# Second layer's attention: the first groups' rows spread by selection products, the rest moved in the background, context products amid a step's scores

## What was changed

QT and KT are no longer filled ahead; only the border rows of pairs 4 and up are, by GpSimd, in the attention stage. A table `spread` of zeros and ones is made in the norm stage. For pairs 0 to 3 of batch 0, products of `spread` with the split parts write all rows of a pair at once into a PSUM bank, copied out by ScalarE (with `big` as a bias for KT) or, for four of them, by VectorE. The first 8 of 24 such jobs stand ahead of the first step; the others (moves, values, projections of batch 1) go one to a step. The other pairs still come by DMA, in 48 transfers of half as many pairs. In a step, PE's order becomes: scores of heads 0 and 1, maxima of a pair, score of head 2, small transposes, context products, score of head 3, maxima of the other pair.

```diff
 class Narrow:
+        self.spread = s.sbuf("spread", [P, 2, 2, 4, P], F16)
+        self.big = s.sbuf("big", [P, 1], F32)
...
 def norm_and_weights(core, c, ins, w):
         @block.gpsimd
         def _(pool):
-            pool.memset(w.QT[:].bitcast(F32), 0.0)
-            pool.memset(w.KT[:].bitcast(F32), float(np.array([BIG, BIG], np.float16).view(np.float32)[0]))
+            pool.memset(w.spread[:].rearrange("p j i q k -> p (j i q k)").bitcast(F32), 0.0).then_inc(cleared, 1)
+            pool.memset(w.big[:], 0.0).then_inc(cleared, 1)
...
+        @block.scalar
+        def _(act):
+            act.wait_ge(cleared, 1)
+            for part in range(2):
+                for pair in range(4):
+                    rows = c.identh[:].rearrange("r (a q d p) -> r a q d p", a=2, q=2, p=4)[:, :, 0, :, pair]\
+                                      .unsqueeze(2).broadcast_to([P, 2, 2, HD1])
+                    to = w.spread[:, 0, part, pair].rearrange("r (a s i d) -> r a s i d", a=2, i=2, d=HD1)
+                    act.copy(to[:, :, 0:2, part, :], rows)
+                    to = w.spread[:, 1, part, pair].rearrange("r (a i s d) -> r a i s d", a=2, s=2, d=HD1)
+                    act.copy(to[:, :, part, :, :], rows)
+
+        norm(block, buffers, c, 1, SA, CA)
...
 def attend_narrow(core, c, w):
+        PROJ = [(b, half, which) for b in range(B) for half in range(2) for which in (1, 0)]
+        MOVES = [(1, half, pair) for half in range(2) for pair in range(2)] + \
+                [(which, half, pair) for pair in (2, 3) for half in range(2) for which in (1, 0)]
+        JOBS = [("project", n) for n in range(4)] + [("move", n) for n in range(len(MOVES))] + \
+               [("values", n) for n in range(4)] + [("project", n) for n in range(4, 8)]
+        FIRST_JOBS = 8
...
         @block.sync
         def _(sp):
             sp.wait_ge(lo_done, 4)
-            load_rows(sp, 0, 0, w.QT, q_in)
+            load_rows(sp, 0, 1)
+            load_shift(sp, 0)
             sp.wait_ge(lo_done, 8)
-            load_rows(sp, 1, 0, w.QT, q_in)
-            load_rows(sp, 1, 1, w.KT, k_in)
-            for G in range(GROUPS):
...
+            load_rows(sp, 1, 0)
+            load_shift(sp, 1)
+            load_rows(sp, 1, 1)
+            for G in range(2, GROUPS):
+                load_shift(sp, G)
...
         @block.gpsimd
         def _(pool):
             pool.memset(V[:], 0.0).then_inc(cleared, 1)
...
+            for T, value in ((w.QT, 0.0), (w.KT, float(np.array([BIG, BIG], np.float16).view(np.float32)[0]))):
+                for a in range(2):
+                    rows = slice(ROWS * a + SHIFT_ROW, ROWS * (a + 1))
+                    pool.memset(T[rows, 4:].rearrange("p q k -> p (q k)").bitcast(F32), value).then_inc(bordered, 1)
...
         @block.tensor
+            def move(out, which, half, pair):
+
+                for part in range(2):
+                    last = pe.matmul(out, w.spread[:, which, part, pair, :],
+                                     split[:, part, which, half * BANK:(half + 1) * BANK],
+                                     start=(part == 0), stop=(part == 1))
+                return last
...
+            for n in range(FIRST_JOBS):
+                job(n)
+                if n in (5, 7):
+                    for pair in range(2):
+                        out = slot()
+                        pe.wait_ge(lo_done, n - 3)
+                        move(out[:, 0, :], 0, (n - 5) // 2, pair).then_inc(filled, 1)
...
             for u in range(TOTAL):
                 e = u - OFF
-                for p in range(2):
-                    if 0 <= e < N:
-                        scores(e, p)
-                    if u < N:
-                        maxima(u, p)
-                if u >= TURN and (u - TURN) % STEPS == 0 and (u - TURN) // STEPS < GROUPS:
-                    turn_lowest((u - TURN) // STEPS)
+                if FIRST_JOBS + u < len(JOBS):
+                    job(FIRST_JOBS + u)
+                if 0 <= e < N:
+                    scores(e, (0, 1))
+                if u < N:
+                    maxima(u, 0)
+                if 0 <= e < N:
+                    scores(e, (2,))
...
                 if 0 <= e - PV_LAG < N:
                     products(e - PV_LAG)
+                if 0 <= e < N:
+                    scores(e, (3,))
+                if u < N:
+                    maxima(u, 1)
+                if u >= TURN and (u - TURN) % STEPS == 0 and u - TURN < N:
+                    turn_lowest((u - TURN) // STEPS)
```

More of the change, by code:

```diff
@@ L1096 @@
 BIG = 2.0 ** 14
+ROWS = 64
+SHIFT_ROW = 32
 class Narrow:
@@ L1123, in norm_and_weights @@
         low_o = s.psum("low_o", [P, D])
-        loaded, product, summed = s.sem("loaded"), s.sem("product"), s.sem("summed")
+        loaded, product, summed, cleared = (s.sem(n) for n in ("loaded", "product", "summed", "cleared"))
         buffers = norm_buffers(s)
         block = s.block()
-        norm(block, buffers, c, 1, SA, CA)
         LOADS = 5 + 4
@@ L1131, in _ @@
         def _(pool):
-            pool.memset(w.QT[:].bitcast(F32), 0.0)
-            pool.memset(w.KT[:].bitcast(F32), float(np.array([BIG, BIG], np.float16).view(np.float32)[0]))
+            pool.memset(w.spread[:].rearrange("p j i q k -> p (j i q k)").bitcast(F32), 0.0).then_inc(cleared, 1)
+            pool.memset(w.big[:], 0.0).then_inc(cleared, 1)
+            pool.wait_ge(cleared, 2)
+            pool.memset(w.big[SHIFT_ROW:ROWS], BIG).then_inc(cleared, 1)
+            pool.wait_ge(cleared, 3)
+            pool.memset(w.big[ROWS + SHIFT_ROW:P], BIG).then_inc(cleared, 1)
+            pool.wait_ge(cleared, 4)
+        @block.scalar
[10 more added lines that the diff above has]
+        norm(block, buffers, c, 1, SA, CA)
         @block.sync
@@ L1164, in _ @@
             for which, scale in ((0, float(HD1) ** -0.5), (1, 1.0)):
-                dve.tensor_scalar(w.wqk[:, which].rearrange("k (a d p) -> k p a d", a=2, p=H // 2),
-                                  w_qkv[:, which].rearrange("k (p a d) -> k p a d", a=2, p=H // 2),
-                                  scale, None, ALU.mult)
+                for q in range(2):
+                    dve.tensor_scalar(w.wqk[:, which].rearrange("k (a q d p) -> k q p a d", a=2, q=2, p=4)[:, q],
+                                      w_qkv[:, which].rearrange("k (q p a d) -> k q p a d", a=2, q=2, p=4)[:, q],
+                                      scale, None, ALU.mult)
             for b in range(B):
@@ L1191, in attend_narrow @@
     RINGS = 3
-    ROWS = 64
-    SHIFT_ROW = 32
     SLOT_PARTS = ((0, 1, 0, 1), (0, 0, 1, 1))
-    ROW_DMAS = 2 * 4
+    ROW_DMAS = 2 * 2 * 4
+    WARM = 4
     SHIFT_DMAS = 2
@@ L1217, in diagonals_until @@
         return sum(diagonal(k) for k in range(e + 1))
-    taken_by, jobs_so_far = {}, 0
+    taken_by, jobs_so_far = {}, WARM
     for u in range(TOTAL):
         e = u - OFF
-        jobs_so_far += 2 * (u < N)
-        for name, n, here in (("lowest", (u - TURN) // STEPS, u >= TURN and (u - TURN) % STEPS == 0 and u - TURN < N),
-                              ("normed", halves_before(e - NORM), last_of_half(e - NORM)),
+        jobs_so_far += u < N
+        for name, n, here in (("normed", halves_before(e - NORM), last_of_half(e - NORM)),
                               ("turned", halves_before(e - CTX), last_of_half(e - CTX) and (e - CTX) // STEPS % 4 == 3),
@@ L1229, in attend_narrow @@
                 taken_by[name, n] = jobs_so_far
+        jobs_so_far += u < N
+        if u >= TURN and (u - TURN) % STEPS == 0 and u - TURN < N:
+            jobs_so_far += 1
+            taken_by["lowest", (u - TURN) // STEPS] = jobs_so_far
     with core.scope() as s:
@@ L1245, in attend_narrow @@
         pv = s.psum("pv", [P, BANK])
-        (projected, hi_done, lo_done, v_copied, cleared, ones_set, filled, taken, maxed, lowest, low_hi, low_lo,
+        (projected, hi_done, lo_done, moved, cleared, bordered, filled, taken, maxed, lowest, low_hi, low_lo,
          shifted, scored, exped, selected, pv_done, ctx_read, inverted) = (
-            s.sem(n) for n in ("projected", "hi_done", "lo_done", "v_copied", "cleared", "ones_set", "filled",
+            s.sem(n) for n in ("projected", "hi_done", "lo_done", "moved", "cleared", "bordered", "filled",
@@ L1249, in attend_narrow @@
                                "taken", "maxed", "lowest", "low_hi", "low_lo", "shifted", "scored", "exped",
                                "selected", "pv_done", "ctx_read", "inverted"))
-        q_in, k_in = ([s.sem(f"{n}{b}") for b in range(B)] for n in ("q_in", "k_in"))
+        rows_in = [[s.sem(f"rows_in{b}{q}") for q in range(2)] for b in range(B)]
         block = s.block()
-        PROJ = [(b, half, which) for b in range(B) for half in range(2) for which in range(2)]
-        def load_rows(eng, b, which, T, arrived):
-            tokens = slice(b * S, (b + 1) * S)
+        PROJ = [(b, half, which) for b in range(B) for half in range(2) for which in (1, 0)]
```

(120 more changed lines are left out.)

## The program it belongs to

```python
def lora_linear(x, w, a, b):
    return x @ w.T + LORA_SCALING * (x @ a.T @ b.T)
...
q = split_heads(lora_linear(x, wq, aq, bq))
k = split_heads(lora_linear(x, wk, ak, bk))
v = split_heads(lora_linear(x, wv, av, bv))
scores = jnp.einsum('bhqd,bhkd->bhqk', q, k) / jnp.sqrt(jnp.float32(HEAD_DIM))
scores = jnp.where(causal, scores, -jnp.inf)
attn = jax.nn.softmax(scores, axis=-1)
ctx = jnp.einsum('bhqk,bhkd->bhqd', attn, v)
ctx = ctx.transpose(0, 2, 1, 3).reshape(B, S, D_MODEL)
return lora_linear(ctx, wo, ao, bo)
```

## The kernel as it stood

| | before |
|---|---|
| median of 3 runs, us | 1448.12 |
| the profiled execution, us | 1450.15 |
| its span, us | 1448.3 |
| PE busy | 1113.5 us (77%) |
| VectorE (DVE) busy | 845.4 us (58%) |
| ScalarE (ACT) busy | 684.7 us (47%) |
| GpSimd (POOL) busy | 308.2 us (21%) |
| mean granted TensorE clock | 0.888 |

### Profiler output for the unedited kernel

How to read it: one execution, slowest core, us unless ns; L and a number is a source line. 1 busy time by engine, 2 the same in 40 slices (tenths; PEclk the granted TensorE clock), 3 DMA queues, 4 the chain that set the end, 5 groups by cost and what they waited for, 6 DMA issues and landing times. The chain is left out here.

```text
span 1448.3 us, 26232 instructions
## 1 busy us (share of the span) xinstructions
PE 1113.5 (77%) x8745; PEld 685.8 (47%) x8745; DVE 845.4 (58%) x1714; ACT 684.7 (47%) x1550; POOL 308.2 (21%) x313
## 2 busy tenths in 40 slices
PE   5859999999886999999587992537888877522862
PEld 3436677766444766776366862312222221221552
DVE  6956777774884777777332338158777781353110
ACT  2865666664684666665221111205666676400310
POOL 2850000000780000000140025200111111103775
PEclk9989999999997999999788996658999997755896
DMA  4021231110004223210117940350000000041342
GB/s 138 1 70 48 86 92 58 58 58 0 1 0 117 60 60 95 79 58 0 35 60 220 281 127 20 40 66 13 2 2 2 2 2 1 7 118 16 75 66 23
DMA packets 80511, 81.63 MB, mean 56 GB/s; under 512 B 9728, under 2 KB 62896, under 8 KB 80304
## 3 DMA queue, kind: packets, MB, share of 16 engines
q1 hardware_dynamic: 69744, 71.54, 17.9%
q0 software_dynamic: 6656, 6.43, 2.8%
q10 hardware_dynamic: 4032, 2.62, 1.0%
HBM read 34.22 MB, written 8.47 MB: 29 GB/s over the span
## 5 line engine op out<-in xcount | busy, mean ns | idle before, releaser
L609 DVE TENSOR_REDUCE negmax<-score 128x1 f32<-128x128 f32 (+7 forms) x256 | 193.9, 757 | 135.3 <-PE score L555 133.6
L1449 ACT ACTIVATE PT<-st 128x512 f32<-128x512 f32 (+3 forms) x384 | 167.5, 490 | 133.4 <-PE st L1362 130.0
L642 ACT ACTIVATE prob<-score,negmax 128x128 f32<-128x128 f32 (+7 forms) x256 | 190.9, 746 | 68.3 <-DVE negmax L609 65.8
L552 PE MATMUL score<-Ks,Qs 128*128 128x512 f16 (+3 forms) x768 | 172.7, 335 | 25.4 <-DMA Vs<-V 21.6
L582 PE MATMUL ctx_ps<-probT,Vs 128*64 128x128 f32 x2304 | 178.3, 283 | 0.0
L397 POOL TENSOR_TENSOR turned<-by_cos,by_sin 128x256 f32<-128x256 f32 x128 | 112.9, 903 | 305.4 <-DVE by_sin L372 303.2
L566 PE MATMUL probT_ps<-identf,prob 128*128 128x128 f32 x1152 | 171.3, 276 | 0.0
L1491 DVE TENSOR_REDUCE parts<-mx 128x2 f32<-128x1024 f32 (+3 forms) x160 | 138.5, 901 | 28.7 <-PE mx L1343 27.6
L598 ACT COPY probT<-probT_ps 128x128 f32<-128x128 f32 (+2 forms) x192 | 81.5, 424 | 126.0 <-PE probT_ps L566 126.0
L582 PEld LDWEIGHTS ctx_ps<-probT,Vs 128*64 128x64 f32 x2304 | 120.9, 136 | 39.1 <-issue 37.2
L566 PEld LDWEIGHTS probT_ps<-identf,prob 128*128 128x128 f32 x1152 | 124.1, 142 | 14.6 <-issue 2.1
(11 more groups left out here) (254 smaller groups left out, 1727.3 us busy)
## 6 DMA issues: line engine op xcount, KB each, us to landing
w_up<-L_ffn_W SPq DMA_DIRECT2D x48, 256.0 KB, 3.3
Qs<-Qp SPq DMA_DIRECT2D x16, 512.0 KB, 3.2
Qs<-Qp SPq DMA_DIRECT2D x32, 256.0 KB, 5.0
Ks<-Kp SPq DMA_DIRECT2D x16, 512.0 KB, 5.4
Vs<-V SPq DMA_DIRECT2D x16, 512.0 KB, 6.0
w_down<-L_ffn_W SPq DMA_DIRECT2D x24, 256.0 KB, 3.8
QT<-split SPq DMA_DIRECT2D x16, 128.0 KB
w_up<-L_ffn_w SPq DMA_DIRECT2D x8, 256.0 KB, 3.5
```

The source lines that it names most:

```text
L552: pe.matmul(out[:, k0:k1], Qs[a][:, order, h, i * P:(i + 1) * P], Ks[a][:, h if k_heads > 1 else 0, k0:k1], start=(order == 0), stop=(orde ...
L609: dve.tensor_reduce(negmax[:, n % 4:n % 4 + 1], score[n % 2][:, 0:width[p]], AX_X, ALU.max, negate=True).then_inc(maxed, 1)
L642: act.activation(prob[n % 2][:, 0:width[p]], score[n % 2][:, 0:width[p]], ACT.Exp, bias=negmax[:, n % 4:n % 4 + 1], accum_out=total[:, p % ...
L1449: act.activation(PT[e % RINGS][:, r, 0:width], st[n % RINGS][:, 0:width], ACT.Exp)\
```

## Timing with the edit

Run time went down by 4.1%.

The changed kernel takes 1388.86 us (median of 4 runs, 1388.17 to 1390.8) where the kernel before takes 1448.44 us (4 runs); the ratio is 0.9592 with a 95% interval of 0.9575 to 0.9608, so 59.6 us are gone.

The account below looks back on a forecast made before the run. The prediction took waits, not work, to bound three stretches: norm, start of attention and steps. Gains of 11 + 29 + 18 = 58 us gave 1390 us, range 1372 to 1411.

Parts of the forecast that it names:

- The norm: Norm stage: VectorE's variance scaling and all behind it wait on GpSimd's fills of QT and KT; their leaving takes 11 us off.
- The start: Start of attention: selection products replace the row-transfer wait, first maxima some 10 us after stage start instead of 46; 36 us.
- The charge for the work moved into the steps: First sixteen steps: value products, second batch's projections and eight more moves cost 7 us, leaving the start net 29 us.
- The steps: Attention steps: products amid scores let a bank's exponentials end meanwhile; nearly 0.2 us off each, 18 us over 96.
- The strongest way to the other side: Attention: fills lock VectorE's copies, transfers delay shift rows, maxima starve; 72 us cost against 40 gained, 1480 us; given little chance.

## Looking back

### Why the prediction came out right, and where it didn't

**The total.** 1390 us were forecast and 1388.86 measured, a gain of 59.6 us where the sum said 58. The main cause of the gain is the start of the second layer's attention: from its first projection to its first score maximum the kernel took 45.78 us and now takes 9.46. Before, the first maximum waited for 2 MB of rows moved by DMA within SBUF, which took 38.5 us from the first issue. With the first groups' rows moved by DMA again, though in a half batch of 1 MB, that stretch took 24.32 us and the kernel 1406.99 us.

**The norm, forecast 11 us, measured 12.2.** The forecast said that GpSimd's two fills held VectorE's scaling of the variance, which stood 13.13 us for work of 0.17 us, and that all that follows waited for it. With the two fills put back alone, the scaling stood 13.13 us again, the norm took 28.44 us instead of 16.13, and the kernel 1401.95 us. The new table's fill takes GpSimd 0.95 us, and its sixteen small copies were done 0.53 us before ScalarE had its next work.

The Trainium skill, in "SBUF — State Buffer", section "Who interferes with whom", says that copies and `tensor_scalar` of VectorE can enter a mode that takes a port pair which it shares with GpSimd, and that the one that comes second is blocked for the whole instruction of the other. The trace agrees in kind: the scaling had to wait while fills ran. In length it goes further: in the kernel before, the scaling was held through the fill that ran and through the next one too (887.71 to 900.84, with the second fill from 893.89 to 900.81).

**The start, 36 us before charges, measured 36.3.** The forecast replaced the wait for the row transfers by products with a table and copies out of PSUM, and put the first maximum some 10 us behind the first projection; it came after 9.46.

**The charge for the work moved into the steps, forecast 7 us, measured 1 to 2.** This term was mis-sized. The moves, the value products and the second batch's projections now stand in the first sixteen steps, and the first 24 steps took 53.29 us instead of 52.94, although PE had 6.7 us more to do there (43.37 against 36.67 us busy). Those steps go nearly at VectorE's pace: it was busy 46.92 of the 53.29 us, 43.8 of them with maxima. Two runs bound the price. With the step's old order put back, but the work still inside, the 24 steps took 54.93 us, 2.0 more than in the kernel before. With all that work put ahead of the first step, the first maximum came 10.6 us later and the 24 steps took only 0.9 us less. Both are net of a gain from the clock, which was granted at 0.71 in the two kernels without this work in the steps and at 0.94 to 0.97 with it. The forecast counted work and didn't ask whether the engine that does it sets the pace there. The net of the start was thus about 35 us, not 29.

**The steps, forecast 18 us, measured 11.7.** This term was mis-sized the other way. The forecast let the context products stand amid a step's scores, so that the exponentials of a bank end meanwhile, and took nearly 0.2 us off each of 96 steps. Over the 72 steps where all engines are at work it is 0.07 us a step, 4.9 us, and 6.8 us came off the stretch behind the last maximum, of which the forecast had no term of its own. The mechanism was there: PE's wait for exponentials fell from 31.7 to 6.3 us in the 72 steps. What the forecast left out is that the change takes the scores of heads 2 and 3 apart. Side by side on the two halves of the array, a pair of 512 columns took 0.39 us; apart, each takes 0.38 or 0.39 us, and the scores' busy time on PE rose from 68.5 to 93.2 us over the kernel. PE was busy 9.8 us longer in the 72 steps and waited more for VectorE's maxima. With the old order put back alone the kernel took 1399.41 us, and its stretches say that the order is worth 11.6 us (1.6 in the 24 steps, 4.4 in the 72, 5.5 behind them). With the two heads put together again behind the context products the kernel took 1404.52 us, so the price is worth paying: without the early score of head 2, ScalarE waited 6.1 us longer in the 72 steps and VectorE 11.4 us. Heads 2 and 3 together ahead of the products were not tried.

Of the 6.8 us behind the last maximum, much may have come by way of the clock. In four runs with the same program there, the stretch took 43.91, 44.27, 45.18 and 45.99 us at a mean granted clock of 0.92, 0.91, 0.88 and 0.87, about 2.1 us for 0.05 of clock. Carried on to the 0.74 of the kernel before, which is an estimate beyond the range of these runs, that makes 5.4 us. Both kernels with the old order had the low clock there (0.74 and 0.77), so the order may act through it; that is not shown, as no run holds the one and changes the other.

The two mis-sized terms, about 6 us each, have opposite signs and cancelled. That is luck: the sum was nearer the measurement than its parts.

**The strongest way to the other side**, at 1480 us, did not come about. It said that GpSimd's fills of V and of the border rows would hold VectorE's copies as in the norm, that the background transfers would hold back the first groups' shift rows, and that the new order would starve the maxima. GpSimd's fills in the attention stage are there (19.71 us of its time in the 24.16 us of the first twelve steps), but VectorE's copies from PSUM, about 0.65 us each, ran beside them:

```profile
902.37 10.48 POOL L1334 MEMSET QT<- 32x6144 f32 x2
902.75 1.29 DVE L1573 CAST QT<-mx 128x512 f16<-128x512 f32 x2 [0.44 <-PE mx L1371]
```

No wait of PE for a transfer, of rows or of shift rows, shows in the new attention. The maxima were not starved: in the 72 steps VectorE waited 31.7 us for their products, where it had waited 38.3.

### What to carry to other kernels

Ahead of charging for work that is moved into a loop, ask which engine sets the pace there: sixteen jobs cost 10.6 us in a row ahead of the loop and 1 to 2 us inside it. When a reordering frees a wait, look at what else the old order gave: two products of 64 rows side by side took 0.39 us and each of them apart as much, and 25 us of freed wait became 5 us of time in the 72 steps. And look at the neighbours of a long fill that nobody waits for; here two such fills held up a stage by 12 us.

### What was not expected of the hardware

VectorE's scaling, issued 0.68 us after a GpSimd fill of 6.92 us had begun, got through only after the next fill too, 13.13 us later, in the kernel before and in the run with the fills put back. A reduction of VectorE behind it shows 12.63 us although it takes 1.22 us alone. Fills by GpSimd beside VectorE's copies out of PSUM held nothing: the copies took about 0.65 us each.

Behind the last maximum the mean granted clock was 0.74 before and 0.77 with the old order put back, and 0.87 to 0.92 in the five runs with the context products amid a step's scores. It stood at 0.50, the lower of its two levels, for 27.31 us before (1211.28 to 1238.59) and for 6.83 and 5.51 us after (1160.33 to 1167.16 and 1180.81 to 1186.32). From the eighth group's minimum until the clock fell, PE was busy 9.36 of 14.29 us before and 15.89 of 20.00 us after. How much of the 6.8 us in that stretch is the clock and how much the order can't be told apart from these runs.
